# A fused cross-attention and feed-forward kernel: the last group and the tail ordered by token tile, one fill in nearly each slot, and the seed of 1/sqrt by ScalarE

## The edit

- The last group's fills are laid out anew in `LAST_SLOTS`, as are group 0's in `ZERO_SLOTS`. In the last group the second norm goes tile by tile, with the statistics in one unit and the rest in the next.
- `xa` and `xt` of the last group's own tile 0 become fills of their own: `X0` in unit 7, `T0` right behind the last unit. So the tail has one tile of each left.
- In the tail `o1` is made in two halves of its contraction: chunks 0 and 1 before the last unit's numerators, chunks 2 and 3 after `out_products(1)`. `out_products(0)` and both low-rank parts of tile 0 follow; tile 0's output is added and stored while tile 1 is still in work; `out_products(3)` comes after `xt`.
- For both norms, in all groups, ScalarE makes a seed of 1/sqrt(var + eps) as exp(-0.5 ln(var + eps)), two instructions on 128x2 or 128x1 elements, and VectorE puts one Newton step of four instructions behind it. Before, VectorE made an integer guess and three Newton steps, twelve instructions. ScalarE's function table that holds both ln and exp is loaded once at the start.

```diff
-RSQRT_GUESS = float(0x5F3759DF)
-NEWTON = 3
-NEWTON_STEPS = 3 * NEWTON + 2
+NEWTON_STEPS = 3
...
-    ZERO_SLOTS = ((("v0",), ("v1",), ("c0", "x0"), ("q0",), ("q1",), ("k2",), ("Wf0", "Wf1"), ("Wf2", "Wf3")),
-                  (("Wo0", "Wo1"), ("Wo2", "Wo3"), ("c1", "x1"), ("k0",), ("k1",), ("k3",), (), ()))
-    LAST_SLOTS = (((), (), (), (), ("h0", "h1"), ("xt", "f0"), ("O0",), ("f3",)),
-                  (("v0",), ("o0",), ("o1",), ("v1",), ("xa",), ("f1",), ("f2",), ("H0",)))
+    ZERO_SLOTS = ((("Wo0", "v0"), ("v1",), ("c0", "c1"), ("k1",), ("q0",), ("q1",), ("Wf0",), ("Wf2",)),
+                  (("Wo1",), ("Wo2", "Wo3"), ("k0",), ("x0", "x1"), ("k2",), ("k3",), ("Wf1",), ("Wf3",)))
+    LAST_SLOTS = ((("o0",), ("v1",), ("h0",), ("h1",), ("xt", "f0"), ("f1",), ("f2",), ("X0",)),
+                  (("v0",), ("o1",), (), ("xa",), (), ("O0",), ("H0",), ("f3",)))
...
+    def low_rank_tiles(it, name):
+
+        return (0,) if name in ("X0", "T0") else (1,) if it is AFTER else (0, 1)
+
+    def times_routed(it, name):
+
+        return it.g + (1 if name in ("X0", "T0") or it is AFTER else 0)
...
+            nc.scalar.preload_act_table_set("natural_log_exp_and_others")
...
+            def seed_rstd(which, n, tiles=range(TT), before=0):
+
+                js = slice(tiles[0], tiles[-1] + 1)
+                act.wait_ge(aggr_done[which], n * TT + (tiles[-1] + 1))
+                nc.scalar.activation(log_var[:, which, js], mv[:, which, js, 1], ACT.Ln, bias=eps[:, 0:1])\
+                    .then_inc(log_var_done[which], 1)
+                act.wait_ge(log_var_done[which], n + (before + 1))
+                nc.scalar.activation(rstd[:, which, js], log_var[:, which, js], ACT.Exp, scale=-0.5)\
+                    .then_inc(rstd_seeded[which], 1)
...
+            def seeds(it, u):
+
+                g = it.g
+                if it is FINAL:
+                    if u in (1, 2):
+                        seed_rstd(1, g - 1, (u - 1,), u - 1)
+                    elif u == 6:
+                        seed_rstd(1, g, (0,), 1)
+                elif u == 3 and it.post:
+                    seed_rstd(1, g - 1)
+                elif it is ZERO and u == 1:
+                    seed_rstd(0, g + 1)
+                elif it.prep and it is not ZERO and u == 0:
+                    seed_rstd(0, g + 1)
...
+                    seeds(it, u)
...
+                    last_unit = it is FINAL and u == UG - 1
+                    if last_unit:
+                        turn_out(g * UG + u, (u - 1) % UG % 2, (u - 1) % UG // 2)
...
+            do_fill(FINAL, "T0")
             turn_out(NG * UG, 1, BG - 1)
             for name in AFTER.names:
+                if name == "h1":
+                    seed_rstd(1, AFTER.g - 1, (1,), 2)
                 do_fill(AFTER, name)
...
-                v, r, t = var[:, which, js], rstd[:, which, js], half_vr2[:, which, js]
-                step, count = newton_step[which], n * NEWTON_STEPS + before * NEWTON_STEPS
-                nc.vector.tensor_scalar(v, mv[:, which, js, 1], LN_EPS, None, ALU.add).then_inc(step, 1)
+                v, r, t = mv[:, which, js, 1], rstd[:, which, js], half_vr2[:, which, js]
+                step, count = newton_step[which], (n + before) * NEWTON_STEPS
+                dve.wait_ge(rstd_seeded[which], n + (before + 1))
+                nc.vector.tensor_tensor(t, r, r, ALU.mult).then_inc(step, 1)
                 dve.wait_ge(step, count + 1)
-                nc.vector.tensor_scalar(t.bitcast(I32), v.bitcast(I32), 1, None, ALU.logical_shift_right).then_inc(step, 1)
+                nc.vector.scalar_tensor_tensor(t, v, LN_EPS, t, ALU.add, ALU.mult).then_inc(step, 1)
                 dve.wait_ge(step, count + 2)
-                nc.vector.tensor_scalar(r.bitcast(I32), t.bitcast(I32), -1.0, RSQRT_GUESS, ALU.mult, ALU.add).then_inc(step, 1)
+                nc.vector.tensor_scalar(t, t, -0.5, 1.5, ALU.mult, ALU.add).then_inc(step, 1)
                 dve.wait_ge(step, count + 3)
-                for k in range(NEWTON):
-                    nc.vector.tensor_tensor(t, r, r, ALU.mult).then_inc(step, 1)
-                    dve.wait_ge(step, count + (3 * k + 4))
-                    nc.vector.scalar_tensor_tensor(t, t, -0.5, v, ALU.mult, ALU.mult).then_inc(step, 1)
-                    dve.wait_ge(step, count + (3 * k + 5))
-                    last = nc.vector.scalar_tensor_tensor(r, t, 1.5, r, ALU.add, ALU.mult)
-                    if k < NEWTON - 1:
-                        last.then_inc(step, 1)
-                        dve.wait_ge(step, count + (3 * k + 6))
-                last.then_inc(rstd_done[which], 1)
+                nc.vector.tensor_tensor(r, r, t, ALU.mult).then_inc(rstd_done[which], 1)
...
-                    if u == 3:
-                        x1_made(it, "o0", "o1")
-                        layer_norm(1, g - 1, x1, hn)
-                    elif u == 6:
+                    if u in (0, 1):
+                        x1_made(it, f"o{u}")
+                        ln_stats(1, g - 1, x1, (u,))
+                    elif u == 5:
                         x1_made(it, "O0")
-                        layer_norm(1, g, x1, hn, (0,))
+                        ln_stats(1, g, x1, (0,))
...
             def next_x(it, u):
 
+                if it is FINAL:
+                    if u in (1, 2):
+                        ln_rstd(1, it.g - 1, (u - 1,), u - 1)
+                        if u == 1:
+                            dve.wait_ge(fill_done, it.done(it.names[0]))
+                        ln_apply(1, it.g - 1, x1, hn, (u - 1,), u - 1)
+                    elif u == 6:
+                        ln_rstd(1, it.g, (0,), 1)
+                        ln_apply(1, it.g, x1, hn, (0,), 1)
...
+                    if "X0" in it.slots[0][u]:
+                        routing(it, "X0")
+                    urgent = u in (1, 5) if it is FINAL else any(name[0] in "cxhfW" for name in it.slots[1][u])
...
             turn_lo(NG * UG - 1, 0, BG - 1)
+            do_fill(FINAL, "T0")
             out_norm(NG * UG)
             turn_lo(NG * UG, 1, BG - 1)
             for name in AFTER.names:
                 do_fill(AFTER, name)
+                if name == "o1":
+                    dve.wait_ge(y_begun, NG)
+                    for j in range(TT):
+                        dve.wait_ge(final_done, j + 1)
+                        add_out(j, attention_bank(j)).then_inc(final_made, 1)
                 if name == "xa":
                     routing(AFTER)
-            dve.wait_ge(y_begun, NG)
-            for j in range(2 * TT):
+            dve.wait_ge(y_begun, NG + 1)
+            for j in range(TT, 2 * TT):
...
+                    turned = (g if name[0] == "O" else g - 1) * UG + (j + 1) * UG // 2
+                    for c in range(KC) if part is None else part:
+                        if c % 2 == 0:
+                            pe.wait_ge(oT_done, turned - 1 + c // 2)
                         last = three(bank, lambda i_: oT[i_][:, c // 2, c % 2, tok], lambda j_: wT["o"][j_][:, c, :], c)
+                    if part is not None and part[-1] < KC - 1:
+                        return
...
+            FIRST_CHUNKS, LAST_CHUNKS = tuple(range(KC // 2)), tuple(range(KC // 2, KC))
+            do_fill(AFTER, "o1", FIRST_CHUNKS)
+            probs_v(NG * UG, 1, BG - 1)
+            do_fill(FINAL, "T0")
             pe.wait_ge(bank_drained[FINAL.bank("H0")], FINAL.drained("H0"))
+            out_products(1, attention_bank(1))
+            do_fill(AFTER, "o1", LAST_CHUNKS)
             out_products(0, attention_bank(0))
-            probs_v(NG * UG, 1, BG - 1)
-            out_products(1, attention_bank(1))
-            do_fill(AFTER, "o1")
+            pe.wait_ge(bank_drained[FINAL.bank("T0")], FINAL.drained("T0"))
+            for j in range(TT):
+                out_lora(j, attention_bank(j)).then_inc(final_done, 1)
             do_fill(AFTER, "h1")
             do_fill(AFTER, "xa")
             pe.wait_ge(bank_drained[AFTER.bank("h1")], AFTER.drained("h1"))
-            for j in (2, 3):
-                out_products(j, attention_bank(j))
+            out_products(2, attention_bank(2))
             do_fill(AFTER, "xt")
+            out_products(3, attention_bank(3))
             pe.wait_ge(bank_drained[AFTER.bank("xt")], AFTER.drained("xt"))
-            for j in range(2 * TT):
+            for j in range(TT, 2 * TT):
```

More of the change, by code:

```diff
@@ L80, in xattn_ffn @@
     QK = ("q0", "q1", "k0", "k1", "k2", "k3")
-    SPLIT = ("c0", "c1", "x0", "x1", "h0", "h1", "H0", "xt", "bt") + LATE
+    SPLIT = ("c0", "c1", "x0", "x1", "h0", "h1", "H0", "xt", "T0", "bt") + LATE
     STEP, STEP_SPLITS = len(ORDER), 7
@@ L93, in xattn_ffn, with __init__ @@
     class Iteration:
-        def __init__(self, g, parity, prep, post, first, slots):
+        def __init__(self, g, parity, prep, post, first, slots, behind=()):
             self.g, self.parity, self.prep, self.post = g, parity, prep, post
```

(100 more changed lines are left out.)

2 lines of the change are left out of this document (removed).

## What the kernel has to compute

```python
def layernorm(x): return (x - mean(x)) / sqrt(var(x) + 1e-5)

def xattn(q, ctx):                       # H=16 heads, dk=8, M=4 superposed channels per head element
    qh, kh, vh = proj(q, Wq, bq), proj(ctx, Wk, bk), proj(ctx, Wv, bv)     # (b, H, s, dk, M)
    each = each + 0.1 * amp * einsum('bhsdi,hij->bhsdj', each, interference)
    scores = einsum('bhqdm,bhkdm->bhqkm', qh, kh) / sqrt(dk)
    out = einsum('bhqkm,bhkdm->bhqdm', softmax(scores, axis=k), vh)
    return out @ Wo.T + bo

def ffn(h):                              # rank routing: 4 ranks (8, 16, 32, 64), the best one by gate
    s = h @ gate_w.T + gate_b
    r = RANKS[argmax(s)]
    return h @ W.T + b + h @ A[:r].T @ B[:, :r].T

x = x + xattn(layernorm(x), ctx)
x = x + ffn(layernorm(x))
```

## Where the time went without the edit

| | |
|---|---|
| median time (3 runs) | 546.79 us (545.8 to 547.27) |
| profiled execution, its own time | 545.68 us |
| its span | 543.9 us |
| busy TensorE matmul (PE) | 498.4 us, 92% |
| busy weight loads (PEld) | 435.9 us, 80% |
| busy VectorE (DVE) | 424.3 us, 78% |
| busy ScalarE (ACT) | 231.9 us, 43% |
| busy GpSimd (POOL) | 143.1 us, 26% |
| chain that ended last | PE 71%, DVE 21%, ACT 2%, issue 2%, DMA 2%, POOL 1% |
| mean granted TensorE clock | 0.972 of full |

### One profiled run, no edit

The page is one execution under the profiler, slowest core; times in us unless marked ns, Lnnn a source line. Parts: engine busy times, 40 slices in busy tenths (PEclk is TensorE's granted clock), DMA queues, the critical chain, the costliest instruction groups (busy, mean ns, idle before and its releaser), DMA issues.

```text
span 543.9 us, 16085 instructions
## 1 busy us (share of the span) xinstructions
PE 498.4 (92%) x7018; PEld 435.9 (80%) x7018; DVE 424.3 (78%) x1064; ACT 231.9 (43%) x478; POOL 143.1 (26%) x125
## 2 busy tenths in 40 slices
PE   4998797999999999999999999999999998869856
PEld 4896796788987889788987998788978897657746
DVE  4768758987788887978798887888798877686743
ACT  2544454446433563255434553356335643333201
POOL 1267204052222504070404322160407030230010
PEclk9999798999999999999999999999999999979887
DMA  7901200010010200020011001020000001000101
GB/s 240 330 3 40 78 2 1 3 69 12 2 42 6 76 2 36 6 78 2 1 42 45 36 2 40 1 80 2 6 37 1 2 4 40 2 1 1 40 1 39
DMA packets 12638, 19.78 MB, mean 36 GB/s; under 512 B 3541, under 2 KB 3541, under 8 KB 12569
## 3 DMA queue, kind: packets, MB, share of 16 engines
q1 hardware_dynamic: 9344, 12.47, 7.2%
q10 hardware_dynamic: 3224, 6.29, 3.4%
HBM read 14.57 MB, written 4.19 MB: 34 GB/s over the span
## 4 chain that ended last, share of the span: by engine, by line
PE 71%; DVE 21%; ACT 2%; issue 2%; DMA 2%; POOL 1%; ACTq 0%; DVEq 0%; SPq 0%; POOLq 0%
PE fill L1012 36%; PE s_exp L1203 9%; PE o_ps L1140 5%; PE o_ps L1147 4%; DVE v_blk L758 3%; PE fill L1100 3%; PE s_exp L1200 3%; DVE rden L881 3%; DVE top L940 3%; PE turn L1180 2%; PE s_max L1164 2%; DVE shift L954 2%; PE s_max L1005 1%; DVE oT_lo L721 1%; DMA qk<-in_L_xattn_Wk_dram 1%
## 5 line engine op out<-in xcount | busy, mean ns | idle before, releaser
L621 ACT ACTIVATE prob<-s_exp 128x1024 f32<-128x1024 f32 x64 | 65.9, 1030 | 171.4 <-PE s_exp L1203 171.4
L416 POOL TENSOR_TENSOR k_top<-qk,chan_mask 128x1024 fp32r<-128x1024 f32 x31 | 58.7, 1892 | 166.7 <-ACT qk L522 134.5
L940 DVE TENSOR_REDUCE top<-s_max 128x16 f32<-128x1024 f32 x64 | 77.8, 1215 | 17.9 <-PE s_max L1164 17.7
L1203 PE MATMUL s_exp<-qk_masked 64*128 64x128 f32 x1024 | 72.8, 283 | 0.0
L469 POOL TENSOR_TENSOR x_y<-x_y,bf_row 128x512 f32<-128x512 f32 x16 | 20.1, 1277 | 189.6 <-DVE x_y L834 189.6
L881 DVE RECIPROCAL rden<-o_ps 128x128 f32<-128x128 f32 x64 | 61.3, 957 | 3.4 <-PE o_ps L1147 1.5
L1203 PEld LDWEIGHTS s_exp<-qk_masked 64*128 64x128 f32 x1024 | 63.8, 192 | 0.0
L588 ACT ACTIVATE qk_masked<-qk,chan_mask 128x256 f32<-128x256 f32 x124 | 55.8, 502 | 0.0
L522 ACT ACTIVATE qk<-fill,bqk 128x256 f32<-128x256 f32 x64 | 28.5, 471 | 59.1 <-PE fill L1012 59.1
L1140 PE MATMUL o_ps<-prob,ones 128*32 128x128 f32 x1024 | 42.1, 283 | 3.6 <-ACT prob L621 2.7
L950 DVE TENSOR_SCALAR shift<-turn 128x128 bf16<-128x128 f32 x64 | 18.4, 287 | 33.1 <-PE turn L1180 32.9
(11 more groups left out here) (182 smaller groups left out, 1243.3 us busy)
## 6 DMA issues: line engine op xcount, KB each, us to landing
c_in<-in_ctx_dram SPq DMA_DIRECT2D x7, 512.0 KB, 3.7
x_in<-in_x_dram SPq DMA_DIRECT2D x7, 512.0 KB, 3.7
out_dram<-x_y SPq DMA_DIRECT2D x7, 512.0 KB, 2.8
qk<-in_L_xattn_Wk_dram ACTq DMA_DIRECT2D x1, 1024.0 KB, 6.4
qk_masked<-in_L_xattn_Wq_dram ACTq DMA_DIRECT2D x1, 1024.0 KB, 10.0
v_blk<-in_L_xattn_Wv_dram ACTq DMA_DIRECT2D x1, 1024.0 KB, 13.7
hT_xbo<-in_L_xattn_Wo_dram ACTq DMA_DIRECT2D x1, 1024.0 KB, 15.9
x_y<-in_L_ffn_W_dram ACTq DMA_DIRECT2D x1, 1024.0 KB, 19.2
```

The lines of the kernel that those rows point to most:

```text
L416: nc.gpsimd.tensor_tensor(k_top[b % 2][:], k_sb[par][:, :, toks].unsqueeze(2).broadcast_to([P, KC, M, S]), chan_mask[:].unsqueeze(1).unsqu ...
L621: nc.scalar.activation(prob[:].rearrange("p a b c n -> p (a b c n)"), s_exp[:].rearrange("p a b c n -> p (a b c n)"), ACT.Exp, scale=SCALE)\
L940: nc.vector.tensor_reduce(top[:, :, 0:2 * M], s_max[:].rearrange("p r k m s -> p r (k m) s"), AX.X, ALU.max)\
L1203: last = mm(s_exp[:, r, kbl, mp, :], k_chan[b % 2][rows, kb, 2 * mp:2 * mp + 2].rearrange("p m s -> p (m s)"), q_par[b % 2][rows, kb].rear ...
```

## Expected

TensorE was taken as nearly always busy in the middle groups, and at both ends as waiting for VectorE with its clock falling. 4.5 + 6.5 + 1.5 = 12.5 us, less 1.5, gave 11 us: 535.8 us, range 529.5 to 542.5.

## Measured

Change in run time: -1.5%.

The kernel after takes 538.7 us in the median (537.17 to 539.27), the one before 547.03 us on the same chip: ratio 0.9845, 95% interval 0.9824 to 0.9867, so 8.3 us less. The profiled execution took 538.49 us with a span of 536.7 us and a mean granted clock of 0.990 (before: 0.972).

What follows compares the result with a forecast made beforehand.

Steps and rivals of the forecast that it cites:

- The middle groups give nothing.: Middle groups: 0 us gained, TensorE nearly always busy, VectorE waiting for ScalarE's seed about as long as its own steps took.
- The 1/sqrt falls from 3.1 to about 1.5 us.: Tail: 3.1 us of dependent steps become two ScalarE and four VectorE steps of about 1.5 us.
- the tail's overlap: Tail: filled norm waits, shorter 1/sqrt, shorter xa and o1's moved half overlap, together about 6.5 us.
- The last group gains 4.5 us by going tile by tile.: Last group: the normed tile's wait mostly goes, VectorE sets units 2 and 3, X0 enters unit 7; 4.5 us gained.
- Less 1.5 us for new waits.: Whole kernel: 1.5 us taken off the summed 12.5 us gain for new waits.
- The tail gains 6.5 us.: Tail: filled norm waits, shorter 1/sqrt, shorter xa and half of o1 moved ahead, together about 6.5 us.
- Moving half of o1 ahead of the last numerators: Tail: half of o1's 3.05 us moves ahead of the last numerators.
- The forecast's halving of xa: Tail: the 3.31 us of xa at a low clock halve with one tile.
- further if the clock holds: Tail: xa shrinks beyond the halving of its 3.31 us if the clock holds; no separate size given.
- The norm's wait of 5.6 us is in the last group, the other 3.8 us in the tail.: Of 9.4 us waiting for normed tiles, 5.6 us placed in the last group, 3.8 us in the tail.
- Group 0 gains 1.5 us.: Group 0: norm loses 1 us of VectorE, new order thins waits and low clock; 1.5 of 3.8 us idle taken.
- The seeds may be queued late on ScalarE, hold VectorE and make the kernel slower, 549 us.: Middle groups: shifts 1.1 us late in each of twelve norms, TensorE loses 13 us, 549 us; slower given 0.06.

## Afterwards

### Why the direction was right and the sizes were not

The kernel got 8.3 us faster (547.0 to 538.7 us) where 11 us had been forecast. The main cause is the shorter 1/sqrt on VectorE, at the few places where TensorE waits for it: with everything of the change but that, the kernel took 544.6 us, 5.9 us more than the full change, and the old kernel with that part alone took 543.1 us, 3.9 us less. What TensorE waits less by it explains 4.2 of the 5.9 us (1.6 in group 0, 2.6 in the last group and the tail) and 3.3 of the 3.9.

Second are the new orders, which alone won 2.1 us (546.7 to 544.6 us) and on top of the 1/sqrt the remaining 4.4 us; each of the two parts is worth about 2 us more with the other there. Their gain lies in the tail: with the last group and the tail put back, the kernel took 541.7 us, 3.0 us more, all of it in the tail, which took 27.8 and 27.9 us in two profiles of the old order with the new 1/sqrt, and 25.1 and 23.5 us in two of the new one. For the new orders of group 0 and of the last group's units no gain could be measured.

- **"The middle groups give nothing."** Right. They take 347.1 us before and 347.2 us after. TensorE is busy 49 of 50 us there at full clock. The reason that VectorE would wait for the seeds as long as its own steps had taken was wrong: from 100 to 400 us VectorE's busy time fell from 250.9 to 240.6 us, and TensorE, which sets the time there, gained nothing by it.
- **"The 1/sqrt falls from 3.1 to about 1.5 us."** Right for the length after, 1.42 us in the tail: 0.30 and 0.21 us on ScalarE, four steps of 0.17 us on VectorE. The 3.1 us before were misread as twelve steps of about 0.17 us: one of them took 0.98 us beside a GpSimd instruction, and with the 1/sqrt put back on VectorE in the new order, where this did not happen, the twelve took 2.33 us. The sum then put the shorter 1/sqrt at 1 us in group 0 and inside the tail's overlap, and gave the last group nothing for it. That term was mis-sized: with the 1/sqrt back on VectorE, group 0 was 2.9 us longer, the last group 2.0 and the tail 0.9 us. These are single profiles, and group 0's figure is within the 4.3 us by which one and the same program varied there; its longer wait, 2.8 against 1.2 us, is not the clock's. A norm that TensorE waits for costs its own length and, where the clock falls behind it, work at half clock.
- **"The last group gains 4.5 us by going tile by tile."** It gained 2.3 us in the trace, and the order is not shown to have won them: with the old order and the new 1/sqrt it took 60.5 us in one profile, with 3.4 us at half clock, and 63.2 us in another, with 10.2 us at half clock; in the new order it took 60.6 us in three profiles. The long wait of unit 4 was traded for one in unit 2, which has the turn of one tile as its only fill; TensorE idled there for 4.35 us until the shifts came, and the clock fell. That unit took 9.59 us, against 6.55 us in the kernel before. X0 and its routing are in the 60.6 us as well.
- **"Less 1.5 us for new waits."** Too small, as far as it can be kept apart from the 4.5 and 6.5 us, which may hold some of these waits too. In the last group and the tail TensorE waited 6.3 us less for the normed tiles (9.4 to 3.1 us), but 5.6 us more for the shifts (0.6 to 6.2 us) and 2.0 us more for the low part of the attention's output (0.6 to 2.6 us).
- **"The tail gains 6.5 us."** It gained 3.0 us. Two steps failed. Moving half of o1 ahead of the last numerators was to save half of 3.05 us; it cost time. TensorE waited 1.47 us for the low part of the unit before, which VectorE makes behind X0's routing, then worked 1.64 us on o1's first half while the exponentials stood ready at 512.6 us (the numerators began at 514.6), and waited again, 1.15 us, for the last output ahead of the second half. With o1 in one piece the kernel took 536.3 us, 2.4 us less. And the clock did not hold: TensorE waited 2.04 us for the norm and 1.27 us behind it, then the clock was at half from 526.0 to 532.8 us; xa took 1.95 us and products 2 and 3 took 2.66 and 2.37 us. With 25 spare transposes in the tail, and 24 in the last group, xa took 1.09 and product 3 took 1.42 us, the tail got 2.4 us shorter and the kernel took 535.9 us. The forecast's halving of xa (3.31 us before) came in the main; "further if the clock holds" came only with the spare transposes.
- **"The norm's wait of 5.6 us is in the last group, the other 3.8 us in the tail."** The wrong way round: the trace of the kernel before shows 3.77 us in the last group and 5.64 us in the tail, which made the last group's term too large. The list of waits, from which they were taken, gives a total and the longest only.
- **"Group 0 gains 1.5 us."** The trace shows 2.0 us up to group 1's first exponential, but with the old order of its fills the kernel took 537.9 us, no more than with the new one. The same program took 56.5 and 60.8 us for group 0 in two profiles, with 1.00 and 0.86 granted from 50 to 75 us. What the order does there is below what these runs can tell; 1.5 us was near the 2.0 us of the trace by luck.
- **"The seeds may be queued late on ScalarE, hold VectorE and make the kernel slower, 549 us."** Not seen: in the middle groups ScalarE's two steps take 0.28 and 0.21 us and are done before, or 0.4 us after, VectorE asks.

The total came nearer than its terms: 8.3 us is the sum of a 1/sqrt worth more than forecast and of orders worth less.

How much of it is the clock? The old kernel with 96 spare transposes, whose results nobody reads, in its three waits for normed tiles took 541.5 us, 5.5 us less than the old kernel, though it only does more work. The new kernel gained 2.8 us by such work. With the clock held in both, 541.5 and 535.9 us are left: about 5.6 us of the change are shorter waits, and the other 2.7 us are clock that was lost less. That is a difference of four medians, and the spare work does not hold the clock everywhere, so it is an estimate.

The Trainium skill, "TensorE: Matmul & The Clock Gate", section "Terms", prices time at the lower clock at that time multiplied by (1 − K/N), which is half of it. By that rule the kernel before, with 0.972 granted over 543.9 us and so some 30 us at half clock, would have lost about 15 us, as an estimate from that page; by the same rule a rise to 0.996 would give back about 13 us. The runs show less: 5.5 us came back when the spare work lifted the mean clock to 0.996. Measurement decides: the rule gives too much here. One reason stands in the trace of the kernel before: of 30.7 us at half clock TensorE was busy 24.7 us and idle for the rest, and in the stretch of the last group VectorE was busy nearly throughout. Its windows (columns: length, busy us and instructions of PE, PEld, DVE, ACT, POOL; granted clock, DMA, GB/s):

```profile
482.40:489.20 6.80, 5.19 (x62) 4.26 (x63) 6.04 (x13) 2.17 (x4) 0.00 (x0) 0.50 0.01 2
...
526.70:537.00 10.30, 7.43 (x35) 7.47 (x36) 4.95 (x24) 1.08 (x2) 0.57 (x1) 0.50 0.00 0
```

How much VectorE's chain hides in the other stretches is not shown.

### What to carry to other kernels

Price a dependent chain of small VectorE steps only where TensorE waits for it, then add what TensorE's next work costs at half clock; spare matmuls in such a wait tell what the clock is worth (5.5 us of 547 here). Before a product is split so that half of it goes ahead, ask what its first half waits for and what it holds up: the whole o1, whose own first chunks cover the wait of the last ones, was 2.4 us faster than the halves. A line of waits with a total and a longest one does not say where each is; look the places up before pricing them. Ask too what TensorE will wait for once a wait is gone: here 6.3 us of waits for the norm went and 7.6 us of others came.

### What else the runs showed of the hardware

- **VectorE's two-operand instructions on SBUF waited for GpSimd's.** In unit 2 of the last group, after (start us, us; the last line is TensorE's wait):

```profile
469.68 1.90 POOL L427 TENSOR_TENSOR k_top<-qk,chan_mask 128x1024 fp32r<-128x1024 f32 x1
...
470.45 1.27 DVE L763 TENSOR_TENSOR oT_lo<-o_sb,oT_hi 128x128 fp32r<-128x128 f32 x1
```

```profile
471.54 1.09 POOL L432 TENSOR_TENSOR q_top<-qk,par_mask 128x512 fp32r<-128x512 f32 x1
...
471.65 0.99 DVE L708 TENSOR_TENSOR half_vr<-rstd 128x1 f32<-128x1 f32 x1
```

```profile
475.27 0.61 PE L1267 MATMUL s_exp<-shift,pick 64*128 64x128 bf16 x8 [4.35 <-DVE shift L1009]
```

  VectorE's instructions of 0.28 and 0.16 us (their medians) took 1.27 and 0.99 us, and ended just behind GpSimd's, at 471.72 and 472.64 against 471.58 and 472.63 us. That is 1.8 us of the 4.35 us that TensorE waited there, as VectorE worked without a gap from 470.45 us to the shifts' end at 475.2 us. In the kernel before, one step of the tail's Newton chain took 0.98 us beside GpSimd's addition of the bias in the same way; the eleven others took 0.15 or 0.16 us. The Trainium skill, "SBUF — State Buffer", section "SBUF: two separate sides", calls the pair of ports that the two engines share an exclusive lock, held for a whole instruction; the trace agrees for these instructions. Which instructions with one operand are held too is open: in the kernel before, a shift of one 128x2 tensor took 0.96 us, ending at 480.40 us with a GpSimd multiply (480.39 us), while the same shift in the tail took 0.15 us beside GpSimd's addition. No run took GpSimd's instructions away, so what they cost the time is not measured.
- **Work that nobody reads made a tuned kernel 1% faster.** The turn of four blocks took 1.09 us behind 3.77 us of idle time and 0.63 us behind 3.49 us of spare transposes.
